# Moving the minimum and addition of an ELU from GpSimd to VectorE in a four-layer graph network kernel, with two ScalarE steps reordered

## The chip, the cores and the metric

The kernel runs on one core of a Trainium2 chip as one program with hand-written queues for the five engines: TensorE (matrix products, PE in the profile), VectorE (DVE), ScalarE (ACT), GpSimd (POOL) and SyncE (SP, which here only issues transfers). The metric is the device time of one execution in microseconds (us), lower is better. The kernel before takes 762.5 us, the median of three runs (761.76 to 762.97).

## What is computed

Four residual layers over a graph of 256 nodes with 768 features and 8192 edges. Each adds to x the result of a graph network on relu(layernorm(x)). The first is a relational network with a gate, the second and third are attention networks of two attention steps each, the fourth is a normalised sum over neighbours. The change lies in the third residual layer, the second attention network, between its two attention steps:

```python
def _L2_gnn_ref(x, edge_index, W1, att_src1, att_dst1, b1, W2, att_src2, att_dst2, b2):
    N = x.shape[0]
    loops = jnp.arange(N, dtype=edge_index.dtype)
    src = jnp.concatenate([edge_index[0], loops])
    dst = jnp.concatenate([edge_index[1], loops])
    h = jax.nn.elu(_gat_layer(x, src, dst, W1, att_src1, att_dst1, b1, concat=True))
    out = _gat_layer(h, src, dst, W2, att_src2, att_dst2, b2, concat=False)
    return out
```

`_gat_layer` multiplies x by W, forms a score per edge and head from two dot products, a softmax over the edges into each node, and sums the neighbours' rows with these weights. Here the first step has 4 heads of 512 columns (2048 in all), the second one head of 768. All products in f32 are made from a high and a low part (three matmuls each).

## The kernel before

All engines run their own queue in the order written, and meet by semaphores. The weights of all layers are one stream of 70 blocks of 128x1536 f32. For each block SyncE loads the raw block into a ring of four (`wraw`), ScalarE copies it to a rounded high part (`split_hi`, line 851, ring of three), and GpSimd subtracts to get the low part (`split_lo`, line 1181, three instructions of 128x512). SyncE loads a block once GpSimd is done with the one four before it, and ScalarE's copy waits until TensorE is done with the block three before it.

The function `heads_4` of each engine spells out the first attention step of the third layer as a list of steps, a letter and a number each:

- TensorE (line 821): `A0`..`A7` are the products with W1 (two for each head), `r` writes a head's row of scores, `t` transposes the head's weights, `o` makes the head's output (in two halves, line 795), `u0`..`u7` are the second step's product with W2, six units a step (lines 301 to 303 by a helper). The order ends `A6 t1 r2 A7 o1 u0 t2 r3 u1 o2 t3 u2 o3 u3 u4 u5 u6 u7`. `u0` waits until VectorE has read the last score (`T7`), each `o` half waits for the low part `l` of the ELU of the head before, whose PSUM bank it takes.
- ScalarE (line 1152): `W` copies a weight block (line 851), `H` stores a piece of the product (line 1036), `R` reads the row of scores and scales it (line 1042), `X` takes the exponentials (line 1049), `S` scales a head's weights (line 1056), `V` copies the transposed weights out of PSUM (line 1063), `e` is the exponential of the ELU (line 1070, two instructions) and `h` the high part of its result (line 1076).
- VectorE (line 1750): `T` reads the scores from a piece (line 1633), `G` scales them (lines 1640 and 1642), `M` takes the maxima (line 1650), `L` the leaky relu (line 1659), `C` the terms of the exponent (lines 1560 to 1562), `P` the weights and their sums (lines 1668 to 1672), `g` the ELU's last operation, max(x + bias, t) (line 1678, two instructions), `l` the low part of its result (line 1685).
- GpSimd (line 1213): `L0`..`L10` are low parts of weight blocks (three instructions each), and `t` is the middle of the ELU, t = min(exp, 1) - 1, one instruction of 128x512 that follows `e` and that `g` waits for. Its order is `L4 L5 t0 t1 L6 L7 t2 t3 L8 L9 t4 t5 L10 t6 t7`.

Each head has two ELU pairs of tiles, numbered p = 0 to 7: pairs 0 and 1 belong to head 0. `L5` is the block for `u0`, `L6` that for `u1`, and so on; the copy `W6` goes with `L6`.

The first attention network (second layer) has an ELU of its own whose minimum and addition are on VectorE already (line 1610, 128x384, in SBUF).

Of the kernel before, what the change touches and what calls it, by code (L numbers as in the profile page):

```python
# [18 lines left out]
ALU = mybir.AluOpType  # L19
# [21 lines left out]
H1, C1 = 8, 96  # L41
H2, C2W = 4, 512
# [15 lines left out]
G1A, G1B = 45, 48  # L58
G2A, G2B = 51, 59
GCN = 67  # L60
NBLK = 70
# [35 lines left out]
def build(nc, ins, out):  # L97
    ctx = ExitStack()
    with ctx:
# [90 lines left out]
        ex = alloc(four, "ex", [P, 2, 2, N])  # L190
# [39 lines left out]
        for name in """warm_ready ld_x ld_eye ld_const ld_sel ld_edge ld_q ld_bcol ld_bg qg_sum w_hi w_lo w_used chain achain pchain  # L230
                ln_var ln_std ln_h lnT lnH lnL edges_ready oh_ready src_ready oh_used counts_mm cr_ready cnt_ready nat_mm
                ones_ready colsum_mm cntT_mm mask_ready deg_ready sdeg cn_ready qT_ready qg_hi qg_lo tmp_step
                rel_hi rel_lo root_mm root_sum root_relu root_h h2_lo hg_hi hg_lo sel_ready lhs_q lhs_c0 lhs_c1 lhs_in lhs_in1 z_ready sig_ready mul_ready fold_ready red_done acc_copied qi_mm
                qi_ready qi_hi qi_lo blend_ready th_ready alpha_ready hn_ready hn_hi hn_lo hnT x_res x_ready arow1_in arow2_in brow_in
                col_done gh_hi gh_lo al_ready fin_mm lay_half gt_ready
                unit_al head_al head_row head_r02 head_lr head_ex head_p head_scaled head_tr head_pT
                out_mm elu_ex elu_t elu_g elu_hi
                al_mul rows_mm r02_ready lr_ready mx_step c2_ready ex_ready pT_mm pT_ready outn_mm uN_ready xe_ready eluN_ready gT_mm gT_hi gT_lo
                b1row_in stored""".split():
            sems[name] = ctx.enter_context(nc.semaphore(name))  # L240
        w_in = [ctx.enter_context(nc.semaphore(f"w_in{s}")) for s in range(RAW)]

        def S(name):
            return sems[name]
# [597 lines left out]
        def _(act):  # L842
# [189 lines left out]
            def heads_4(order):  # L1032

                def store(e):
                    piece_wait(act, G2A, NAT_G2A, e, None)
                    act.copy(hG[:, e % 2, e // 2 * 512:e // 2 * 512 + 512], ps[:, g2a_bank(e), :]).then_inc(S("gh_hi"), 1)

                def small(m):
                    act.wait_ge(S("head_row"), m + 1)
                    if m >= 2:  # L1040
                        act.wait_ge(S("head_lr"), m - 1)
                    act.activation(r2[:, m % 2, :], ps[:, 3, 0:N], ACT.Copy, scale=SLOPE).then_inc(S("head_r02"), 1)

                def exps(m):
                    act.wait_ge(S("head_lr"), m + 1)
                    act.wait_ge(S("c2_ready"), 5 + m)
                    for dt in range(NT):
                        w = ps[:, 2, dt * N:(dt + 1) * N]
                        i = act.activation(w, w, ACT.Exp, bias=c2[:, dt, m:m + 1])
                    i.then_inc(S("head_ex"), 1)  # L1050

                def scale(m):
                    act.wait_ge(S("head_p"), m + 1)
                    for dt in range(NT):
                        w = pN[:, m % 2, dt, :]
                        i = act.activation(w, w, ACT.Copy, scale=zG[:, dt, m:m + 1])
                    i.then_inc(S("head_scaled"), 1)

                def evict(m):
                    act.wait_ge(S("head_tr"), m + 1)  # L1060
                    if m >= 2:
                        act.wait_ge(S("out_mm"), 2 * (m - 1))
                    act.copy(pG[:, m % 2, :, :].rearrange("p s n -> p (s n)"), ps[:, 4, :]).then_inc(S("head_pT"), 1)

                def elu_exp(p):
                    act.wait_ge(S("out_mm"), p + 1)
                    if p >= 2:
                        act.wait_ge(S("elu_g"), p - 1)
                    for k in range(2):
                        i = act.activation(ex[:, p % 2, k, :], ps[:, p % 2, k * N:(k + 1) * N], ACT.Exp,  # L1070
                                           bias=bcol[:, 32 + 2 * p + k:33 + 2 * p + k])
                    i.then_inc(S("elu_ex"), 1)

                def elu_hi(p):
                    act.wait_ge(S("elu_g"), p + 1)
                    act.copy(gTH[:, 2 * p:2 * p + 2, :].rearrange("p k n -> p (k n)"), ps[:, p % 2, :])\
                       .then_inc(S("elu_hi"), 1)

                table(ACT.Exp)
                for step in order.split():  # L1080
                    {"W": lambda j: split_hi(G2A + 3 + j), "H": store, "R": small, "X": exps, "S": scale, "V": evict,
                     "e": elu_exp, "h": elu_hi}[step[0]](int(step[1:]))
# [48 lines left out]
            def load_bias(bias):  # L1131
# [17 lines left out]
            act.wait_ge(S("lay_half"), 2)  # L1149
            load_bias(ins["brow2"])  # L1150
            ln_relu(2)
            heads_4("W0 H0 H1 W1 W2 R0 H2 X0 H3 W3 S0 W4 V0 R1 H4 X1 H5 W5 S1 e0 e1 h0 h1 W6 V1 R2 H6 X2 H7 W7 S2 e2 e3 "
                    "h2 h3 W8 V2 R3 X3 W9 S3 e4 e5 V3 h4 h5 W10 e6 e7 h6 h7")
            tiles_units(G2B, 3, CT2, BY2, 6)
            attention_1(3)

# [15 lines left out]
        @block.gpsimd  # L1172
        def _(pool):
            def split_lo(i):

                if i >= NBLK:
                    return
                pool.wait_ge(S("w_hi"), i + 1)
                for v in range(3):
                    cs = slice(v * (BLK // 3), (v + 1) * (BLK // 3))  # L1180
                    m = pool.tensor_tensor(wL[:, i % SPL, cs], wraw[:, i % RAW, cs], f(wH[:, i % SPL, cs]), ALU.subtract)  # L1181
                m.then_inc(S("w_lo"), 1)

            for i in range(QG + 3, HG[0] + 5):
                split_lo(i)
            for g in range(2):
                base = g * B * CPB
                if g:
                    for i in range(HG[0] + 5, HG[1] + 5):
                        split_lo(i)  # L1190

                def folds(c, k, wait):
                    pool.wait_ge(S("mul_ready"), c + 1)
                    if wait:
                        pool.wait_ge(S("red_done"), c - FR + 1)
                    src = prod[:, k % PR, :]
                    pool.tensor_tensor(fold[:, k % FR, :], src[:, 0:CH // 2], src[:, CH // 2:CH], ALU.add)\  # L1197
                        .then_inc(S("fold_ready"), 1)

                for k in FOLDS:  # L1200
                    folds(base + k, k, k >= FR)
                with pool.Fori(1, B) as b:
                    for k in FOLDS:
                        folds(b * CPB + (base + k), k, True)

            for i in range(HG[1] + 5, G1A + 3):
                split_lo(i)

            def elu_low(p):

                pool.wait_ge(S("elu_ex"), p + 1)
                w = ex[:, p % 2, :, :].rearrange("p k n -> p (k n)")
                pool.tensor_scalar(w, w, 1.0, -1.0, ALU.min, ALU.add).then_inc(S("elu_t"), 1)  # L1213

            for i in range(G1A + 3, G2A + 3):
                if i == G1B + 2:
                    pool.wait_ge(S("c2_ready"), 3)
                if i == G2A + 2:
                    pool.wait_ge(S("pT_ready"), H1 + 2)
                split_lo(i)  # L1220
            for step in "L0 L1 L2 L3 L4 L5 t0 t1 L6 L7 t2 t3 L8 L9 t4 t5 L10 t6 t7".split():
                if step[0] == "L":
                    split_lo(G2A + 3 + int(step[1:]))
                else:
                    elu_low(int(step[1:]))
            for i in range(G2A + 14, NBLK):
                if i == GCN + 2:
                    pool.wait_ge(S("pT_ready"), H1 + 4)
                split_lo(i)
# [5 lines left out]
        def _(dve):  # L1235
            steps = [0]

            def link(ins_):

                steps[0] += 1  # L1240
                ins_.then_inc(S("chain"), 1)
                dve.wait_ge(S("chain"), steps[0])
# [60 lines left out]
            for t in range(ET):  # L1303
# [7 lines left out]
                n = (t - 4 * SHARED - 4) // 2  # L1311
# [312 lines left out]
            def heads_4(order):  # L1624
# [47 lines left out]
                    dve.reciprocal(zG[:, :, m:m + 1], zG[:, :, m:m + 1]).then_inc(S("head_p"), 1)  # L1672

                def elu(p):
                    dve.wait_ge(S("elu_t"), p + 1)
                    for k in range(2):
                        w = ps[:, p % 2, k * N:(k + 1) * N]
                        i = dve.scalar_tensor_tensor(w, w, bcol[:, 32 + 2 * p + k:33 + 2 * p + k], ex[:, p % 2, k, :],
                                                     ALU.add, ALU.max)
                    i.then_inc(S("elu_g"), 1)  # L1680
# [168 lines left out]
```

## Time and profile before

| | us |
|---|---|
| median of three runs | 762.5 |
| the profiled execution, whole | 758.4 |
| its span in the trace | 756.6 |
| PE busy | 693.9 (92%) |
| DVE busy | 488.6 (65%) |
| ACT busy | 441.3 (58%) |
| POOL busy | 493.2 (65%) |

The span is from the first to the last instruction of the trace; 1.8 us of the execution lie around it. Time points below are counted from the start of the span. The step between the two attention steps of the third layer lies at 645 to 713. The granted clock of TensorE is given as a share of its full rate of 2.4 GHz; 0.50 is 1.2 GHz.

### The profile page before, as it was taken

The numbers are of one execution on the slowest core, as the hardware profiler recorded it, in microseconds if no ns is written. First come the engines' busy times: TensorE is split into PE (matmuls) and PEld (weight loads), VectorE is DVE, ScalarE is ACT, GpSimd is POOL, SyncE is SP. The second block draws the span as 40 slices with busy tenths as digits, with TensorE's granted clock in tenths as the row PEclk, the third lists the DMA queues.
The fourth block names the chain that finished last, engine by engine and source line by source line (L and its number), as shares of the span: only waits on it lengthen the run. The fifth ranks groups of instructions, "written<-read, shape, count | busy, mean of one in ns | idle before, by whom it ended". The sixth has DMA issues, their size and how long they took to land.

```text
span 756.6 us, 12331 instructions
## 1 busy us (share of the span) xinstructions
PE 693.9 (92%) x4269; PEld 581.8 (77%) x4275; DVE 488.6 (65%) x862; ACT 441.3 (58%) x598; POOL 493.2 (65%) x389
## 2 busy tenths in 40 slices
PE   7999999979999999999889999998978999688996
PEld 3558889857777789789677777797868777588966
DVE  7982265489999953116499999924586657643363
ACT  3962444688888854554688888844443335553411
POOL 0003696699999978994889999978410627676720
PEclk9999999999999999999999999999989999999998
DMA  8031363261123114553251321055511255322101
GB/s 342 30 126 42 125 203 131 78 175 42 43 59 88 62 42 150 195 198 126 66 145 42 73 54 42 9 191 185 202 42 43 83 229 169 109 86 84 43 22 42
DMA packets 19456, 79.75 MB, mean 105 GB/s; under 512 B 3537, under 2 KB 3921, under 8 KB 19153
## 3 DMA queue, kind: packets, MB, share of 16 engines
q1 hardware_dynamic: 18832, 75.45, 31.2%
q10 hardware_dynamic: 576, 3.67, 1.2%
q8 instruction: 30, 0.49, 0.3%
q14 instruction: 18, 0.14, 0.1%
HBM read 65.74 MB, written 0.79 MB: 88 GB/s over the span
## 4 chain that ended last, share of the span: by engine, by line
PE 59%; DVE 16%; POOL 9%; issue 5%; ACT 5%; DMA 4%; SPq 2%; DVEq 0%; POOLq 0%; ACTq 0%
PE ps L301 11%; PE ps L303 11%; PE ps L302 11%; PE ps L577 8%; PE ps L594 6%; DVE prod L1428 5%; POOL wL L1181 4%; POOL fold L1197 3%; PE ps L558 2%; DMA lhs<-qgL 2%; PE ps L404 2%; DMA wraw<-in_weights 2%; ACT wH L851 2%; POOL ex L1213 2%; PE ps L604 1%
## 5 line engine op out<-in xcount | busy, mean ns | idle before, releaser
L1181 POOL TENSOR_TENSOR wL<-wraw,wH 128x512 fp32r<-128x512 f32 x201 | 258.7, 1321 | 217.4 <-ACT wH L851 188.6
L1428 DVE TENSOR_TENSOR prod<-ps,qT 128x1024 f32<-128x1024 f32 x192 | 223.1, 1216 | 10.3 <-PE ps L594 7.4
L1197 POOL TENSOR_TENSOR fold<-prod 128x512 f32<-128x512 f32 x176 | 219.3, 1284 | 15.5 <-PE ps L594 14.3
L968 ACT ACTIVATE ps<-ps 128x1024 f32<-128x1024 f32 x192 | 192.1, 1010 | 29.9 <-PE ps L577 25.9
L577 PE MATMUL ps<-sel,lhs 128*128 128x512 f32 x384 | 138.7, 444 | 17.5 <-DVE prod L1428 12.3
L851 ACT CAST wH<-wraw 128x1536 fp32r<-128x1536 f32 x70 | 103.5, 1479 | 62.8 <-PE ps L303 61.4
L594 PE MATMUL ps<-eye,fold 128*128 128x128 f32 x704 | 107.4, 276 | 2.4 <-POOL fold L1197 2.1
L594 PEld LDWEIGHTS ps<-eye,fold 128*128 128x128 f32 x704 | 87.7, 146 | 20.6 <-POOL fold L1197 2.1
L577 PEld LDWEIGHTS ps<-sel,lhs 128*128 128x128 f32 x384 | 58.4, 191 | 38.4 <-DVE prod L1428 29.2
L301 PE MATMUL ps<-wH,hTH 128*128 128x512 f32 (+1 forms) x216 | 80.5, 373 | 3.7 <-DVE hTL L1262 2.8
L303 PE MATMUL ps<-wH,hTL 128*128 128x512 f32 (+1 forms) x216 | 79.6, 368 | 0.0
L302 PE MATMUL ps<-wL,hTH 128*128 128x512 f32 (+1 forms) x216 | 79.5, 368 | 0.0
L301 PEld LDWEIGHTS ps<-wH,hTH 128*128 128x128 f32 x216 | 40.7, 188 | 12.2 <-issue 3.6
L472 PE MATMUL ps<-ohD,ohS 128*128 128x512 bf16 x122 | 42.3, 391 | 5.9 <-DVE ohD L1282 5.6
L303 PEld LDWEIGHTS ps<-wH,hTL 128*128 128x128 f32 x216 | 40.7, 188 | 7.2
L302 PEld LDWEIGHTS ps<-wL,hTH 128*128 128x128 f32 x216 | 40.7, 189 | 6.9
L1397 DVE TENSOR_TENSOR xrL<-ps,xrH 128x512 fp32r<-128x512 f32 x18 | 12.4, 688 | 50.6 <-ACT xrH L932 50.6
L301 PE MATMUL ps<-wH,gTH 128*128 128x256 f32 x132 | 39.3, 298 | 3.5 <-DVE al L1633 3.5
L303 PE MATMUL ps<-wH,gTL 128*128 128x256 f32 x132 | 38.7, 293 | 0.0
L302 PE MATMUL ps<-wL,gTH 128*128 128x256 f32 x132 | 38.5, 292 | 0.0
L473 PE MATMUL ps<-ohD,ohS 128*128 128x256 bf16 x128 | 35.6, 278 | 0.9 <-DVE ohD L1282 0.5
L604 PEld LDWEIGHTS ps<-bcol,accT 128*128 128x128 f32 x192 | 28.6, 190 | 5.3 <-ACT accT L961 1.4
(202 smaller groups left out, 1332.9 us busy)
## 6 DMA issues: line engine op xcount, KB each, us to landing
wraw<-in_weights SPq DMA_DIRECT2D x70, 768.0 KB, 4.4
lhs<-qgH SPq DMA_DIRECT2D x32, 96.0 KB, 2.8
lhs<-qgL SPq DMA_DIRECT2D x32, 96.0 KB, 2.4
lhs<-hgH SPq DMA_DIRECT2D x14, 192.0 KB, 2.7
lhs<-hgL SPq DMA_DIRECT2D x14, 192.0 KB, 3.1
arow<-in_att ACTq DMA_DIRECT2D x1, 2048.0 KB, 9.2
qT<-in_qT SPq DMA_DIRECT2D x1, 1536.0 KB, 8.3
arow<-in_att SPq DMA_DIRECT2D x2, 768.0 KB, 7.2
```

The costliest lines, as they stand in the source:

```text
L301: pe.matmul(dst, a[0], b[0], start=start, stop=False, **kw)
L302: pe.matmul(dst, a[0], b[1], start=False, stop=False, **kw)
L303: return pe.matmul(dst, a[1], b[0], start=False, stop=stop, **kw)
L472: pe.matmul(ps[:, 4 + 2 * st, :], s, oh[:, 0:512], start=start, stop=stop)
L577: m = pe.matmul(ps[:, 2 * (k % ZR) + h, :], lhs[:, par, half, ft * P:(ft + 1) * P], sel[:, h, :], start=True, stop=True)
L594: m = pe.matmul(ps[:, 6 + k // GC % 2, ft % 2 * P:(ft % 2 + 1) * P], src[:, s * P:(s + 1) * P], identity, start=half == 0 and s == 0, stop ...
L604: m = pe.matmul(ps[:, 6 + par, 256 + v * NB:256 + (v + 1) * NB], accT[:, par, v * P:(v + 1) * P], bcol[:, 48:48 + NB], start=v == 0, stop= ...
L851: act.copy(wH[:, i % SPL, :], wraw[:, i % RAW, :]).then_inc(S("w_hi"), 1)
L968: act.activation(z, z, ACT.Sigmoid).then_inc(S("sig_ready"), 1)
L1181: m = pool.tensor_tensor(wL[:, i % SPL, cs], wraw[:, i % RAW, cs], f(wH[:, i % SPL, cs]), ALU.subtract)
L1197: pool.tensor_tensor(fold[:, k % FR, :], src[:, 0:CH // 2], src[:, CH // 2:CH], ALU.add)\
L1428: dve.tensor_tensor(prod[:, k % PR, :].rearrange("p (l n) -> p l n", n=NB), banks(2 * (k % ZR), 2).rearrange("p (l n) -> p l n", n=NB), q. ...
```

## The change

GpSimd no longer does the ELU's minimum and addition; its queue holds only low parts of weight blocks. VectorE's `elu` step (`g`) now waits for `e` itself, does the minimum and addition in place in SBUF, waits for its own result, and goes on as before. In ScalarE's list, in each of the three places where a head's ELU meets the next head's start, `V` (the copy of the weights) and `R` (the row) move: for head 1 `V1 R2` go between `h0` and `h1`, ahead of `W6`; for head 2 `V2 R3` go ahead of `W8`; for head 3 `V3` goes between `h4` and `h5`.

```diff
-            heads_4("W0 H0 H1 W1 W2 R0 H2 X0 H3 W3 S0 W4 V0 R1 H4 X1 H5 W5 S1 e0 e1 h0 h1 W6 V1 R2 H6 X2 H7 W7 S2 e2 e3 "
-                    "h2 h3 W8 V2 R3 X3 W9 S3 e4 e5 V3 h4 h5 W10 e6 e7 h6 h7")
+            heads_4("W0 H0 H1 W1 W2 R0 H2 X0 H3 W3 S0 W4 V0 R1 H4 X1 H5 W5 S1 e0 e1 h0 V1 R2 h1 W6 H6 X2 H7 W7 S2 e2 e3 "
+                    "h2 h3 V2 R3 W8 X3 W9 S3 e4 e5 h4 V3 h5 W10 e6 e7 h6 h7")
...
-            def elu_low(p):
-
-                pool.wait_ge(S("elu_ex"), p + 1)
-                w = ex[:, p % 2, :, :].rearrange("p k n -> p (k n)")
-                pool.tensor_scalar(w, w, 1.0, -1.0, ALU.min, ALU.add).then_inc(S("elu_t"), 1)
-
-            for i in range(G1A + 3, G2A + 3):
+            for i in range(G1A + 3, NBLK):
...
-            for step in "L0 L1 L2 L3 L4 L5 t0 t1 L6 L7 t2 t3 L8 L9 t4 t5 L10 t6 t7".split():
-                if step[0] == "L":
-                    split_lo(G2A + 3 + int(step[1:]))
-                else:
-                    elu_low(int(step[1:]))
-            for i in range(G2A + 14, NBLK):
...
                 def elu(p):
-                    dve.wait_ge(S("elu_t"), p + 1)
+                    dve.wait_ge(S("elu_ex"), p + 1)
+                    w = ex[:, p % 2, :, :].rearrange("p k n -> p (k n)")
+                    link(dve.tensor_scalar(w, w, 1.0, -1.0, ALU.min, ALU.add))
                     for k in range(2):
                         w = ps[:, p % 2, k * N:(k + 1) * N]
                         i = dve.scalar_tensor_tensor(w, w, bcol[:, 32 + 2 * p + k:33 + 2 * p + k], ex[:, p % 2, k, :],
```

## Rows read from the trace of the kernel before

**Rows 1.** Waits, 612 to 722: engine, line, waited for; total us, times, longest.
```profile
DVE ps L1678 <- POOL ex L1213: 25.0, 8, 6.4
ACT gTH L1076 <- DVE ps L1678: 21.4, 8, 4.6
```

**Rows 2.** Chain that ended last, in order of time: start, us, what.
```profile
644.13 3.73 POOL wL L1181 x3
647.96 3.82 POOL ex L1213 x2
651.80 0.90 DVE ps L1678 x2
...
653.20 1.48 ACT wH L851
...
712.66 2.29 PE ps L404 x10
```

**Rows 3.** TensorE's timeline: start, us, line, form, [idle before <- releaser].
```profile
655.22 3.72 PE L795 MATMUL ps<-pG,hG 128*128 128x256 f32 x16 [3.14 <-ACT pG L1063]
662.44 0.39 PE L301 MATMUL ps<-wH,gTH 128*128 128x256 f32 x1 [3.50 <-DVE al L1633]
...
668.36 0.60 PE L783 MATMUL ps<-eye,pN 128*128 128x128 f32 x4
...
679.21 0.66 PE L783 MATMUL ps<-eye,pN 128*128 128x128 f32 x4 [2.08 <-ACT pN L1056]
...
687.61 3.69 PE L795 MATMUL ps<-pG,hG 128*128 128x256 f32 x16 [1.93 <-DVE gTL L1685]
690.95 0.47 PE L301 MATMUL ps<-wH,gTH 128*128 128x256 f32 x1
```

**Rows 4.** TensorE by stretch: window, length, busy (instructions), granted clock, DMA.
```profile
664.00:666.00 2.00, 2.00 (x12) 0.50 0.00 0
...
681.00:684.00 3.00, 3.00 (x16) 0.50 0.25 51
...
691.00:695.00 4.00, 4.00 (x35) 1.00 0.21 69
```

**Rows 5.** Groups by line, 612 to 722 and 570 to 583; GpSimd's timeline, 585.
```profile
L1213 POOL TENSOR_SCALAR ex<-ex 128x512 f32<-128x512 f32 x8 | 15.2, 1926 | 0.0
...
L1610 DVE TENSOR_SCALAR xe<-xe 128x384 f32<-128x384 f32 x4 | 1.4, 355 | 0.6 <-ACT xe L1105 0.6
...
585.54 7.54 POOL L1181 TENSOR_TENSOR wL<-wraw,wH 128x512 fp32r<-128x512 f32 x6 [18.45 <-ACT wH L851]
```

**Rows 6.** Timelines of VectorE and GpSimd, 628 to 636: VectorE beside weight blocks.
```profile
628.95 1.22 DVE L1561 SCALAR_TENSOR_TENSOR ms<-xs 128x2 f32<-128x2 f32 x1
...
634.52 1.28 DVE L1642 TENSOR_SCALAR ald<-al 128x2 f32<-128x2 f32 x1
...
633.23 7.52 POOL L1181 TENSOR_TENSOR wL<-wraw,wH 128x512 fp32r<-128x512 f32 x6 [3.08 <-ACT wH L851]
```

**Rows 7.** ScalarE's timeline: the ELU's exponentials, high part and a head's scaling.
```profile
644.75 1.57 ACT L1070 ACTIVATE ex<-ps,bcol 128x256 f32<-128x256 f32 x4
650.91 0.59 ACT L1076 CAST gTH<-ps 128x512 fp32r<-128x512 f32 x1 [4.59 <-DVE ps L1678]
...
678.25 0.91 ACT L1056 ACTIVATE pN<-pN,zG 128x256 f32<-128x256 f32 x2
```

**Rows 8.** VectorE's timeline, 645 to 673.
```profile
645.37 0.15 DVE L1642 TENSOR_SCALAR ald<-al 128x2 f32<-128x2 f32 x1
...
652.59 1.44 DVE L1685 TENSOR_TENSOR gTL<-ps,gTH 128x512 fp32r<-128x512 f32 x2
655.48 0.42 DVE L1650 CUSTOM_DVE_ANT_0 tmp<-ps,mask 128x256 f32<-128x256 f32 x1 [1.45 <-ACT r L1042]
...
672.81 0.42 DVE L1650 CUSTOM_DVE_ANT_0 tmp<-ps,mask 128x256 f32<-128x256 f32 x1 [1.45 <-ACT r L1042]
```

**Rows 9.** DMA issues on the page: KB each, median us to landing.
```profile
wraw<-in_weights SPq DMA_DIRECT2D x70, 768.0 KB, 4.4
```

More of the change, by code:

```diff
@@ L236, in build @@
                 unit_al head_al head_row head_r02 head_lr head_ex head_p head_scaled head_tr head_pT
-                out_mm elu_ex elu_t elu_g elu_hi
+                out_mm elu_ex elu_g elu_hi
                 al_mul rows_mm r02_ready lr_ready mx_step c2_ready ex_ready pT_mm pT_ready outn_mm uN_ready xe_ready eluN_ready gT_mm gT_hi gT_lo
@@ L1219, in _ @@
                     pool.wait_ge(S("pT_ready"), H1 + 2)
-                split_lo(i)
-            for step in "L0 L1 L2 L3 L4 L5 t0 t1 L6 L7 t2 t3 L8 L9 t4 t5 L10 t6 t7".split():
-                if step[0] == "L":
-                    split_lo(G2A + 3 + int(step[1:]))
-                else:
-                    elu_low(int(step[1:]))
-            for i in range(G2A + 14, NBLK):
                 if i == GCN + 2:
```

## The prediction

> **What bounds the kernel now.** I first read the waits of the stage that the change touches: VectorE waits 25.0 us in eight pieces for GpSimd's part of the ELU, and ScalarE 21.4 us for VectorE's part that follows [rows 1]. Idle time of such engines counts only where TensorE waits too, so the chain that ended last comes next. GpSimd's part is on it: behind a weight block of 3.73 us come two ELU instructions of 3.82 us together, then VectorE's max, then a weight copy on ScalarE [rows 2]. Last, TensorE's timeline from the end of product A7 on: it stands still four times, 3.14 us ahead of `o1` (for the copy `V1`), 3.50 ahead of `u0` (for VectorE's last score, `T7`), 2.08 ahead of `t3` (for the scaling `S3`) and 1.93 ahead of `o3` (for the low part `l`) [rows 3], 10.65 us in all. After two of these pauses the granted clock falls to 0.50, the 1.2 GHz level [rows 4]; what that costs I take from `u0`, which needs 5.92 us from 662.44 to `t2` at 668.36, while from `u3` at 690.95 to 712.66 five such steps take 21.71, 4.34 each [rows 2, 3]: 1.6 a stretch, which at half speed lasts twice that. So TensorE loses some 14 us between 652 and 688, and no step of this stage can gain more. From 690.95 on it is the bound.
>
> **What leaves and what comes, by itself.** Eight GpSimd instructions of 1.926 us go [rows 5]. Eight on VectorE come. The same operation on 128x384 in SBUF takes 0.355 us there, four times, while GpSimd stood idle for 18.45 us [rows 5]; by columns 512 are 0.47, and as part of it is a fixed cost I take 0.42. The wait for its own result adds some 0.05.
>
> What no row shows is how this operation fares beside GpSimd at work, and it will start beside a weight block. The nearest rows are VectorE's small operations in SBUF beside such blocks: six GpSimd instructions run from 633.23 to 640.75, 1.25 each, so that the first ends near 634.48 and the second near 635.74; a TENSOR_SCALAR of VectorE that begins at 634.52 ends at 635.80, just behind the second, after 1.28 us [rows 6], while the same line takes 0.15 at 645.37 [rows 8]; an operation of two inputs took 1.22 [rows 6]. So the ends are no wait (0.42) and a wait to the end of the running GpSimd instruction (up to 1.28, then 0.42). I take the second, because one of the rows is the same kind of instruction. GpSimd's next instruction is then 0.42 later.
>
> The Trainium skill's page "SBUF — State Buffer" (section "Who interferes with whom") calls this pair of ports an exclusive lock: the one that comes second is fully blocked for the whole instruction, and tensor_scalar is among the operations that take it. It speaks against putting this step on VectorE while GpSimd streams blocks; by it the sum is the one with the wait, by its absence the gain is some 3 us larger. The rows agree for operations of 128x2, and no run here shows it at 128x512. The page "GPSIMD Engine Reference" (section "Engine selection") says that one-input operations run at roughly line rate on GpSimd, by which the swap would bring next to nothing on its own; the trace disagrees, 1.926 us against 0.355 for three quarters of the columns.
>
> **Pairs 0 and 1.** ScalarE's exponentials are done at 645.53 and 646.32 [rows 7], VectorE is free at 645.52 [rows 8]. Today GpSimd starts on them only at 647.96, after its block [rows 2]. Now VectorE's first waits to the block's second boundary, 646.65 (644.13 and two of 1.26), and ends at 647.07; the max adds 0.90 [rows 2]: 648.0. The second waits for the block's last instruction, pushed to 648.33: 648.75, then 649.65, against 652.70 today. ScalarE does `h0` in 0.59 [rows 7], then `V1` and `R2`, whose inputs have been there since `t1` and `r2` ended at about 648, so they cost nothing more than their 0.9 us: `R2` ends at 649.5, `h1` at 650.3, `W6` at 651.8. VectorE's `l0 l1` end at 650.95. `M2`, which today waits 1.45 us for the row and starts at 655.48 [rows 8], starts at 651.0.
>
> `o1` can now start when `A7` ends, at 652.08: all of its 3.14 is gone. From `M2` to `u0` today's path takes 6.96 (655.48 to 662.44), with the same block beside it as before; so `u0` starts at 657.96. `o1` ends at 655.8, so 2.2 of the 3.50 stay: 1.3 gained. Today a pause of 2.08 was followed by a half-clock stretch and one of 1.93 was not [rows 3, 4]; I keep one stretch here.
>
> **Pairs 2 and 3.** `P2`, `S2` and the exponentials come 4.5 earlier and end near 659.3. GpSimd's block for `W7` runs from about 657.1 to 660.9; with two small operations of `G3` before it VectorE's turn comes as late as 660.9, so the max of pair 2 ends at 662.2, that of pair 3 (GpSimd idle) at 663.5, and `h3` at 664.1. `u0` with its slow stretch ends at 663.9, `t2` at 664.35. So `V2` ends at 664.9 and `R3` at 665.3: here the move of `V2 R3` ahead of `W8` takes one copy of 1.48 [rows 2] off the path. `M3` goes from 672.81 [rows 8] to 665.4, and `S3`, which ends at 679.16 [rows 7], to 671.7. TensorE meanwhile does `r3`, `u1` to 669.05 and `o2` to 672.5: the 2.08 ahead of `t3` are gone, and with the pause the second slow stretch, 1.6.
>
> **Pairs 4 and 5.** The exponentials end at 672.5 and 673.3, beside the block of `W9` (671.0 to 674.8). With a wait to its boundary each, the max operations end at 674.85 and 676.5, `l4` at 677.1, `l5` at 677.8. `u2`, at full clock, ends at 677.3, and `o3` starts there; its second half, which needs `l5`, comes 1.7 later. The 1.93 are gone.
>
> **What is moved past what.** `W6`, `W8` and with them their GpSimd blocks now stand behind `V` and `R`. Relative to their copies they are 1 us later, in time they are earlier: the block of `W8` ends near 670.6 and is first needed by `u3` at 680.7; that of `W6` ends at 655.6 and is needed by `u1` at 664.7. The cover is thus 9 us; without it each us of delay would be on the path. The ring's transfers of 4.4 us [rows 9] are issued when a block four earlier is done, so they move forward with the blocks. ScalarE now waits at `V2` for `t2` with `W8` and `X3` queued behind it; `X3` needs `M3`, which needs `R3`, so it loses nothing. VectorE waits for `e` where it waited for GpSimd, with the same work behind it. Pairs 6 and 7 lie beside `u3` to `u5` and are needed by the later units only: free today, and still.
>
> **The sum.** 3.14 + 1.3 + 2.08 + 1.93 + 1.6 = 10.05, and the replay says the same: `o3` from 687.61 to 677.3, 10.3. Then the five units and all behind them move as they are. Call it 10.2: the span goes from 756.6 to 746.4, the profiled execution from 758.4 to 748.2. The median of the runs lies 4.1 above the profiled execution; I take the same microseconds off it: 762.5 - 10.2 = 752.3.
>
> **The rivals.**
> - No half-clock stretch after `u0`'s shorter pause: then `u0` ends 1.6 earlier, the next wait is `V2`'s for `h3`, and `l4` sets `o3` at 676.4: gain 11.2, 751.3. For it: the pause of 1.93 without a fall; against: that of 2.08 with one.
> - VectorE doesn't wait for GpSimd at all. Then the first two max operations end at 646.9 and 648.2, `M2` starts at 649.7, `u0` at 656.6 after 0.85 of pause, no slow stretch, `o3` at 674.4: gain 13.2, 749.3. Against it: the waits of 1.28 and 1.22 [rows 6].
> - VectorE gets its turn only when the whole block is done: pair 1's max ends at 650.5, `u0` starts at 658.75, `o3` at 679.1: gain 8.5, 754.0. Against it: the operation at 634.52 got in between the second and the third of six [rows 6].
> - The gain is hidden: `o1` comes earlier, but `T7`, and so `u0`, hangs on something else, and the pause only moves: 762.5. Against it: `M2` waits for ScalarE's row alone, which moves by 4.5.
> - Slower, by the clock: the half-clock stretch after `u0` doesn't end after 3.2 us but lasts as long as products alternate with transposes, to `u3` and beyond. Half of its length is lost; from about 24 us on (the 1.6 and all of the 10.2 are lost) the change costs time; 30 us give 765.7. For it: `u0` and `u2` both fell to 1.2 GHz after a pause; against: both came back by the end of the step, and the clock was 1.00 from 691 on [rows 4].
>
> **How the numbers follow.** Forecast 0.40; no slow stretch 0.22; no port wait 0.08; wait for whole blocks, or another wait of that size, 0.18; hidden 0.07; slower 0.05. The range from 749.0 to 755.5 takes in the first four but for some 0.07 of the fourth's less favourable end, about 0.81. 0.2% is 1.5 us, about what a measurement of this kernel can tell from no change. Faster 0.88, same 0.07, slower 0.05.
>
> **What would show it.** Right: eight VectorE instructions on `ex` of 0.4 to 1.7 us, `V1` before 650, no pause ahead of `o1` and `t3`, one of about 2 us ahead of `u0`, `o3` near 677, and after it the same 25 us to the end of `u7`. Wrong: VectorE operations of 2 us and more on `ex`, a pause ahead of `u1` or `u3` for a GpSimd block, or more half-clock stretches than one.

## The result and the profile after

The changed kernel takes 753.4 us (median of six runs) against 762.8 us for the kernel before (also six; three of them gave the 762.5 that was known beforehand): 9.4 us less, ratio 0.9899, 95% interval 0.9872 to 0.9925. The forecast was 752.3 us.

The waits on GpSimd are gone. This is the view of [rows 1] after the change (engine, line, waited for; total us, times, longest):

```profile
ACT gTH L1076 <- DVE ps L1667: 7.4, 7, 1.6
...
DVE ex L1664 <- ACT ex L1070: 4.4, 4, 2.3
```

VectorE now waits 4.4 us in all for the exponentials where it waited 25.0 for GpSimd, and ScalarE 7.4 for VectorE instead of 21.4. TensorE's timeline, as in [rows 3]:

```profile
655.47 3.62 PE L795 MATMUL ps<-pG,hG 128*128 128x256 f32 x16
662.31 0.58 PE L301 MATMUL ps<-wH,gTH 128*128 128x256 f32 x1 [3.22 <-DVE al L1620]
669.43 0.60 PE L783 MATMUL ps<-eye,pN 128*128 128x128 f32 x4
...
679.29 0.66 PE L783 MATMUL ps<-eye,pN 128*128 128x128 f32 x4 [1.09 <-ACT pN L1056]
684.40 3.69 PE L795 MATMUL ps<-pG,hG 128*128 128x256 f32 x16 [0.17 <-DVE gTL L1674]
```

Of the four pauses the one ahead of `o1` (3.14 before) is gone, the one ahead of `u0` stays at 3.22 (3.50), `t3` waits 1.09 (2.08) and `o3` 0.17 (1.93).

The two traces can't be compared by the clock on the wall: the first exponential of the ELU, ahead of which nothing was changed, starts at 648.27 in this trace and at 644.75 in that of before [rows 7]. So distances from that exponential are used here and for all experiments. `u0` starts 14.04 after it (17.69 before), `o3` 36.13 (42.86), and `u7` ends 61.02 after it (67.75 before; its end is taken as the start of the matmuls of line 404 behind it in TensorE's timeline, 712.50 in the trace of before). That is 6.7 us gained up to `o3`, where 10.3 were forecast, and the same 6.7 to the end of the stage. VectorE's and GpSimd's timelines show where the rest went:

```profile
649.22 1.26 DVE L1664 TENSOR_SCALAR ex<-ex 128x512 f32<-128x512 f32 x1 [0.17 <-ACT ex L1070]
...
651.31 0.59 DVE L1664 TENSOR_SCALAR ex<-ex 128x512 f32<-128x512 f32 x1
...
654.09 0.41 DVE L1637 CUSTOM_DVE_ANT_0 tmp<-ps,mask 128x256 f32<-128x256 f32 x1
...
655.56 0.65 DVE L1547 TENSOR_TENSOR xs<-mx,al 128x2 f32<-128x2 f32 x1
656.24 1.19 DVE L1548 SCALAR_TENSOR_TENSOR ms<-xs 128x2 f32<-128x2 f32 x1
657.46 1.19 DVE L1549 TENSOR_TENSOR c<-ald,ms 128x2 f32<-128x2 f32 x1
...
670.98 0.42 DVE L1637 CUSTOM_DVE_ANT_0 tmp<-ps,mask 128x256 f32<-128x256 f32 x1 [2.99 <-ACT r L1042]
...
672.46 1.23 DVE L1547 TENSOR_TENSOR xs<-mx,al 128x2 f32<-128x2 f32 x1
673.72 1.20 DVE L1548 SCALAR_TENSOR_TENSOR ms<-xs 128x2 f32<-128x2 f32 x1
674.96 1.19 DVE L1549 TENSOR_TENSOR c<-ald,ms 128x2 f32<-128x2 f32 x1
```

```profile
654.90 3.73 POOL L1181 TENSOR_TENSOR wL<-wraw,wH 128x512 fp32r<-128x512 f32 x3 [3.28 <-ACT wH L851]
...
672.38 3.74 POOL L1181 TENSOR_TENSOR wL<-wraw,wH 128x512 fp32r<-128x512 f32 x3 [6.95 <-ACT wH L851]
```

The three small operations of `C2` (lines 1547 to 1549) lie wholly beside GpSimd's block and end with its three instructions: 3.1 us, from 655.56 to 658.65. `C3` takes 3.7 us the same way. And TensorE by stretch, as in [rows 4], shows a longer stretch at 1.2 GHz (granted clock 0.50; a slow stretch below):

```profile
662.00:664.00 2.00, 1.69 (x8) 0.50 0.11 43
664.00:666.00 2.00, 2.00 (x11) 0.50 0.00 0
666.00:668.00 2.00, 2.00 (x11) 0.50 0.75 224
668.00:670.00 2.00, 2.00 (x18) 0.87 0.41 169
```

`u0` therefore takes 7.12 us to `t2` (5.92 before, 4.34 at full clock).

### The profile page after: what moved, and what is told of

The parts are those of the page before. It is cut to its first block, busy times and chain, and to the rows that moved or that the text cites. A ratio compares the mean times of both kernels' runs of the same rounds, so it can differ in the third digit from the quotient of the medians.

```text
span 751.8 us, 12329 instructions
## 1 busy us (share of the span) xinstructions
PE 695.0 (92%) x4269; PEld 583.8 (78%) x4275; DVE 498.9 (66%) x870; ACT 441.5 (59%) x598; POOL 478.7 (64%) x381
## 4 chain that ended last, share of the span: by engine, by line
PE 63%; DVE 19%; POOL 5%; issue 5%; ACT 5%; DMA 1%; SPq 1%; DVEq 0%; POOLq 0%; ACTq 0%
PE ps L301 12%; PE ps L303 12%; PE ps L302 12%; PE ps L577 8%; PE ps L594 6%; DVE prod L1415 6%; POOL fold L1197 3%; PE ps L472 2%; PE ps L558 2%; POOL wL L1181 2%; PE ps L404 2%; ACT ps L968 2%; PE ps L604 1%; PE ps L473 1%; ACT wH L851 1%
## 5 line engine op out<-in xcount | busy, mean ns | idle before, releaser
L577 PEld LDWEIGHTS ps<-sel,lhs 128*128 128x128 f32 x384 | 58.7, 192 | 37.2 <-DVE prod L1415 29.7
```

Of the source, the lines that this page charges most:

```text
L577: m = pe.matmul(ps[:, 2 * (k % ZR) + h, :], lhs[:, par, half, ft * P:(ft + 1) * P], sel[:, h, :], start=True, stop=True)
```

## The experiments

The question was which part of the change brings the gain, and what took the 3.6 us by which this stage fell short of the forecast. Each kernel is timed beside the kernel before on the same chip. In the table e0 is the start of the first exponential of the ELU in the kernel's trace, and the next columns count from it.

| kernel | e0 | `u0` starts | `u0` to `t2` | `o3` starts | `u7` ends | median us | ratio to before (95%) |
|---|---|---|---|---|---|---|---|
| before | 644.75 | 17.69 | 5.92 | 42.86 | 67.75 | 759.0, 760.8 | 1 |
| changed, first trace | 648.27 | 14.04 | 7.12 | 36.13 | 61.02 | 753.4 | 0.9899 (0.9872 to 0.9925) |
| a1 changed, again | 646.31 | 14.06 | 5.71 | 34.76 | 59.66 | 749.9 | 0.9878 (0.9845 to 0.991) |
| a2 orders alone | 646.11 | 17.41 | 7.09 | 43.22 | 69.79 | 762.0 | 1.004 (1.0017 to 1.0063) |
| a3 ELU alone | 648.64 | 14.34 | 7.09 | 35.48 | 60.38 | 753.3 | 0.9899 (0.9868 to 0.9929) |
| a4 changed, blocks later | 645.63 | 11.58 | 4.38 | 29.27 | 54.07 | 745.6 | 0.982 (0.9795 to 0.9845) |
| b1 changed, pause filled | 647.81 | 14.05 | 4.38 | 33.38 | 58.26 | 749.5 | 0.9845 (0.9819 to 0.9872) |
| b3 GpSimd's ELU, blocks later | 647.15 | 14.97 | 4.38 | 37.59 | 65.71 | 759.1 | 0.9965 (0.9937 to 0.9993) |

The kernel before took 759.0 us beside the a kernels and 760.8 beside the b kernels. b2, in which the exponential itself moves, is not in the table. Each row rests on one trace of its kernel.

**The changed kernel again (a1).** No edit.

> The changed kernel itself, again, as the measure for the three kernels beside it. Six runs gave 753.4 us against 762.8 (ratio 0.990). Expected 752 to 755. In its first trace `u0` began 14.0 us after the first exponential of the ELU (17.7 in the kernel before), `o3` 36.1 after it (42.9 before). All experiments are read by these two distances, since the time up to the first exponential, which no change here touches, differed by 3.5 us between two traces.

The median is 749.9 us, below the 752 to 755 expected; but the kernel before took 759.0 this time, so the gain is 9.2 us again. In its trace

```profile
660.37 0.58 PE L301 MATMUL ps<-wH,gTH 128*128 128x256 f32 x1 [3.25 <-DVE al L1620]
666.08 0.60 PE L783 MATMUL ps<-eye,pN 128*128 128x128 f32 x4
```

`u0` comes as expected, but the slow stretch is shorter: `u0` to `t2` is 5.71 instead of 7.12, and `o3` is 1.4 us earlier for it. So a difference of 1.4 us between two traces of one kernel can be the clock alone.

**ScalarE's order alone (a2).** The kernel before with one edit (the part of ScalarE's list that differs is shown, as in all experiments):

```diff
-W5 S1 e0 e1 h0 h1 W6 V1 R2 H6 X2 H7 W7 S2 e2 e3 h2 h3 W8 V2 R3 X3 W9 S3 e4 e5 V3 h4 h5 W10
+W5 S1 e0 e1 h0 V1 R2 h1 W6 H6 X2 H7 W7 S2 e2 e3 h2 h3 V2 R3 W8 X3 W9 S3 e4 e5 h4 V3 h5 W10
```

> The kernel before with ScalarE's new order alone; GpSimd keeps its part of the ELU. Theory A (the gain comes from the ELU no longer waiting behind GpSimd's blocks, the orders only pass it on): `V1` no longer waits for `h1 W6`, so `o1` starts when `A7` ends, but `M2` still waits for `l1`, 1.5 us earlier than before; `u0` 16.2 after the first exponential, `o3` 40 after it, 2.6 us gained, ratio 0.9965. Theory B (the orders bring the gain, GpSimd's part was hidden): ratio 0.990 as with the whole change.

It is slower than the kernel before by 0.4%: ratio 1.004, interval 1.0017 to 1.0063. Both theories missed: theory B had 1% gained, theory A 2.6 us. TensorE and VectorE in its trace:

```profile
654.78 3.69 PE L795 MATMUL ps<-pG,hG 128*128 128x256 f32 x16 [1.35 <-DVE gTL L1685]
663.52 0.58 PE L301 MATMUL ps<-wH,gTH 128*128 128x256 f32 x1 [5.04 <-DVE al L1633]
...
689.33 5.38 PE L795 MATMUL ps<-pG,hG 128*128 128x256 f32 x16 [3.49 <-DVE gTL L1685]
```

```profile
656.78 0.63 DVE L1560 TENSOR_TENSOR xs<-mx,al 128x2 f32<-128x2 f32 x1
657.44 1.19 DVE L1561 SCALAR_TENSOR_TENSOR ms<-xs 128x2 f32<-128x2 f32 x1
658.67 1.19 DVE L1562 TENSOR_TENSOR c<-ald,ms 128x2 f32<-128x2 f32 x1
```

`o1` waits 1.35 instead of 3.14, for the low part `l`, where theory A had it start without a wait. `M2` starts 9.20 us after the first exponential, 1.5 earlier than before, as theory A had it; but `u0` starts at 17.41, only 0.3 earlier. The row comes earlier, so `C2` begins earlier against GpSimd's block, and its third operation, which took 0.17 behind the block in the kernel before, now takes 1.19 beside it. `C3` does the same (1.23, 1.20, 1.19). What the order gains for `M` is lost again in `C`, and the half clock costs more: `u0` to `t2` takes 7.09 instead of 5.92, and `o3`, behind a pause of 3.49 instead of 1.93, takes 5.38 instead of 3.69, while the slow stretch that followed `t3` before doesn't come.

**The ELU alone (a3).** The changed kernel with ScalarE's list of before (the diff of a2 the other way round).

> The changed kernel with ScalarE's old order: VectorE does the minimum and addition, `V` and `R` stand behind the weight copies as before. Theory A: `M2` starts 7.5 us after the first exponential (5.8 with the whole change, 10.7 before), `u0` 15.7, `o3` 38.2: some 4.7 of the 6.7 us in this stretch stay, ratio 0.9925. Theory B: ratio 1.000.

Ratio 0.9899, as with the whole change in its first timing. `o3` comes 35.48 after the first exponential:

```profile
684.12 3.69 PE L795 MATMUL ps<-pG,hG 128*128 128x256 f32 x16 [0.17 <-DVE gTL L1674]
```

The two traces of the changed kernel with its new order have 36.13 and 34.76, the first with a slow stretch of the same length. Theory B falls. Theory A has the cause right and the split wrong: it gave the order 2.0 us of the stage, and no gain from it shows there. In time the two lie 3.4 us apart beside each other (753.3 against 749.9), with intervals that overlap; runs of like mean granted clock don't differ that way (a3 751.1 us at 0.984, a1 751.3 and 751.9 at 0.983; a3 753.2 to 753.7 at 0.977, a1 754.7 at 0.976). `M3` starts 24.0 us after the first exponential here and 22.7 in the first trace with the new order. But here `C3` is

```profile
674.09 0.33 DVE L1547 TENSOR_TENSOR xs<-mx,al 128x2 f32<-128x2 f32 x1
674.46 1.21 DVE L1548 SCALAR_TENSOR_TENSOR ms<-xs 128x2 f32<-128x2 f32 x1
675.70 0.16 DVE L1549 TENSOR_TENSOR c<-ald,ms 128x2 f32<-128x2 f32 x1
```

and takes 1.8 us, with its third operation behind the block, against 3.7 in the changed kernel. So `t3` starts 30.4 after the first exponential, between the 31.0 and 29.7 of the two traces of the changed kernel.

**Weight copies later (a4).** The changed kernel with

```diff
-R2 h1 W6 H6 X2 H7 W7 S2 e2 e3 h2 h3 V2 R3 W8 X3 W9 S3 e4 e5 h4 V3 h5 W10 e6
+R2 h1 H6 X2 H7 W6 S2 e2 e3 W7 h2 h3 V2 R3 X3 W8 S3 e4 e5 h4 V3 h5 W9 W10 e6
```

> The changed kernel with ScalarE's weight copies moved so that GpSimd's blocks don't run beside VectorE's three small operations `C2` and `C3`: `W6` behind `H7`, `W7` behind `e3`, `W8` behind `X3`, `W9 W10` behind `h5`. Theory A1 (what the forecast missed is mostly port waits: `C2` took 3.1 us and `C3` 3.7 where three operations take 0.6 beside an idle GpSimd): `C2` and `C3` take under 1 us each, `u0` begins 11.7 after the first exponential, `t3` doesn't wait, `o3` under 33; 3 to 5 us less than the changed kernel, 749 to 750. Theory A2 (it is the half-clock stretch alone): the distances to `u0` and `t3` shrink, but as long as `u0` comes after a pause it takes 7 us and the time is within 1 us of the changed kernel.

745.6 us, ratio 0.982 (0.9795 to 0.9845): 4.3 us less than the changed kernel beside it, as theory A1 had it (its 749 to 750 us are 3 to 5 less than the first timing, 753.4). VectorE, GpSimd and TensorE:

```profile
652.92 0.15 DVE L1547 TENSOR_TENSOR xs<-mx,al 128x2 f32<-128x2 f32 x1
653.11 0.16 DVE L1548 SCALAR_TENSOR_TENSOR ms<-xs 128x2 f32<-128x2 f32 x1
653.31 0.16 DVE L1549 TENSOR_TENSOR c<-ald,ms 128x2 f32<-128x2 f32 x1
```

```profile
656.33 7.87 POOL L1181 TENSOR_TENSOR wL<-wraw,wH 128x512 fp32r<-128x512 f32 x6 [7.35 <-ACT wH L851]
```

```profile
657.21 0.39 PE L301 MATMUL ps<-wH,gTH 128*128 128x256 f32 x1 [0.81 <-DVE al L1620]
661.59 0.60 PE L783 MATMUL ps<-eye,pN 128*128 128x128 f32 x4
...
670.20 0.60 PE L783 MATMUL ps<-eye,pN 128*128 128x128 f32 x4
...
674.90 3.61 PE L795 MATMUL ps<-pG,hG 128*128 128x256 f32 x16
```

With GpSimd idle, the same three operations take 0.55 us in all. `u0` comes 11.58 after the first exponential (11.7 expected) with a pause of 0.81, its step takes 4.38, `t3` and `o3` don't wait. `M2` starts 5.82 after the first exponential in this trace and in the first one of the changed kernel, so the 2.5 us by which `u0` is earlier are `C2`'s waits beside GpSimd's block, and they lie ahead of the slow stretch. Theory A2 doesn't survive as the whole cause. With the pause gone the slow stretch went too, so behind `u0` this run can't separate the two; b1 does.

**The pause filled (b1).** The changed kernel with ten extra products, whose results nobody reads, between `o1` and `u0`:

```diff
+                def fill(n):
+                    keep_warm(n, 4)
...
-A7 o1 u0 t2
+A7 o1 k10 u0 t2
```

> The changed kernel with ten extra products of 512 columns (0.23 us each at full clock), written to a free PSUM bank between `o1` and `u0`, so that TensorE doesn't stand still there; everything else stays, the pause ahead of `u0` was 3.25 us. Theory C1 (the half-clock stretch that follows comes from the pause): `u0` starts at the same 14.0 us after the first exponential, the step from `u0` to `t2` takes 4.4 us instead of 5.7 to 7.1, and 1.3 to 2.7 us are gained, ratio to the kernel before 0.984 to 0.987. Theory C2 (the clock falls because of the products themselves, whatever goes ahead): the step stays at 5.7 or more, the time as in the changed kernel (0.988).

```profile
658.26 2.67 PE L404 MATMUL ps<-cntS,ones 128*128 128x512 f32 x10
661.86 0.39 PE L301 MATMUL ps<-wH,gTH 128*128 128x256 f32 x1 [0.93 <-DVE al L1623]
666.24 0.60 PE L783 MATMUL ps<-eye,pN 128*128 128x128 f32 x4
```

`u0` starts where it did (14.05), and its step takes 4.38: no fall of the clock. `o3` comes 1.4 and 2.8 us earlier than in the two traces of the changed kernel. Theory C2 falls, as far as one trace can show it. Between this kernel and a4, neither of which has the slow stretch, `o3` still moves by 4.1 us (33.38 to 29.27): so the waits of `C2` and `C3` beside GpSimd's blocks are the larger part of what a4 gains, and the slow stretch the smaller. By the ratios, 0.9845 against 0.9878, b1's own gain is within the intervals and not shown in time.

**All copies later (b2).** The kernel a4 with `W5` moved too:

```diff
-X1 H5 W5 S1 e0 e1 h0 V1
+X1 H5 S1 e0 e1 W5 h0 V1
```

> The kernel with the later weight copies, and `W5` too behind the first two exponentials. In it TensorE still waited 0.8 us ahead of `u0` and nowhere else from `o1` to the end of `u7`. Theory A1: the row of head 2 comes 1 us earlier, the pause goes, `u0` starts 16.2 us after `o0` instead of 17.0; 0.8 us less, 744 to 746. If something else sets `u0` (the score of the last piece, the stored piece `H7`), the pause stays and so does the time.

745.2 us, ratio 0.9786 (0.9758 to 0.9813), the lowest of all and within the 744 to 746 expected. Here the exponential itself moved, so the distances count from `o0`, which starts at 641.95:

```profile
654.56 3.62 PE L795 MATMUL ps<-pG,hG 128*128 128x256 f32 x16
662.29 0.60 PE L783 MATMUL ps<-eye,pN 128*128 128x128 f32 x4
...
675.61 3.61 PE L795 MATMUL ps<-pG,hG 128*128 128x256 f32 x16
```

`t2` starts 20.3 us after `o0` (21.4 in a4), `o3` 33.7 (34.7 in a4, 48.3 before), and TensorE waits nowhere from `o1` to the end of `u7`. The pause is gone with the earlier row, as theory A1 had it. Beside a4 the gain of 1.0 us in the trace is not shown in time: the two were timed in different sessions and their intervals overlap.

**GpSimd's ELU with the copies later (b3).** The kernel before with ScalarE's list of a4 and

```diff
-L5 t0 t1 L6 L7 t2 t3 L8 L9 t4 t5 L10 t6 t7
+L5 t0 t1 L6 t2 t3 L7 L8 t4 t5 L9 L10 t6 t7
```

> The kernel before (ELU on GpSimd) with ScalarE's new order and the later weight copies; GpSimd's order follows them: L5 t0 t1 L6 t2 t3 L7 L8 t4 t5 L9 L10 t6 t7. Theory A1 (two separate costs: the ELU's wait for GpSimd, and the small operations' wait for the ports): `C2` and `C3` take 0.6 us each, but the ELU still starts behind a block; `u0` 15.1 after the first exponential, `o3` 38.6 (42.9 before, 34.8 with the change, 29.3 with the change and later blocks), 4 us gained, ratio 0.9945. A rival (once the blocks are out of the way GpSimd does the ELU as well): ratio 0.985 or below.

759.1 us, ratio 0.9965 (0.9937 to 0.9993): 1.6 us gained, where theory A1 had 4 and the rival 11 or more. `u0` at 14.97 is as theory A1 gave it (15.1), `o3` at 37.59 a little earlier (38.6). `C2` takes 0.55 us here too. Of the 5.3 us gained at `o3` only 2.0 are left at the end of `u7`:

```profile
684.74 5.20 PE L795 MATMUL ps<-pG,hG 128*128 128x256 f32 x16 [3.48 <-DVE gTL L1685]
...
704.23 0.36 PE L301 MATMUL ps<-wH,gTH 128*128 128x256 f32 x1 [1.49 <-POOL wL L1181]
```

`o3` waits 3.48 for the ELU and runs through a slow stretch, and a later unit waits 1.49 for a GpSimd block that stands behind the ELU instructions. So the two costs are separate: with the copies in the same places the ELU on VectorE is still worth about 1.5% (a4's 0.982 against 0.9965). GpSimd's ELU still stands behind the blocks `L5`, `L6` and `L8` here; an order with `t` ahead of them was not tried, so it is not shown that GpSimd can't do better.

## Why the prediction came out right, and which of its steps did not

**The time** was 753.4 us in a range of 749.0 to 755.5, 9.4 us gained where 10.2 were forecast. The stage that the forecast worked out gave less, 6.7 and 8.1 us up to `o3` in two traces. That the time came within 1.1 us of the forecast is therefore in part luck. Three of the forecast's own signs of being right did not come: `t3` still waits (1.09), the pause ahead of `u0` is 3.22 and not about 2, and `o3` comes 36.13 after the first exponential where 677 would have been 32.3. The two traced executions themselves lie only 4.8 us apart (758.4 and 753.6), as the later one reached the first exponential 3.5 us later. The rest of the gain is the clock elsewhere and run by run, as far as the runs show it: beside a1, runs of both kernels with a mean granted clock of 0.983 or 0.984 took 758.2 to 759.4 us before and 751.3 to 751.9 after, some 7 us apart, while three of six runs after had 0.985 or more (748.3 us), which none of the sixteen before had. Why the changed kernel's clock falls less often was not settled; b1 shows only that one such stretch hangs on one pause.

**Where the 3.6 us went.** Counted from the first exponential, the forecast has `u0` at 13.2, and it came at 14.04: 0.8 us, worked out below. The slow stretch took 1.2 us more than forecast (7.12 against 5.92), `t3` waited 1.1 and `o3` 0.2 where the forecast had nothing. The last 0.3 are small differences on TensorE.

**The ELU's own steps were right.** VectorE's operation took 1.23 to 1.38 us in the first pair of each head and 0.59 to 0.61 in the second, beside a block, as with the forecast's wait to the end of the running GpSimd instruction. The last max of pair 1 ended 4.55 after the first exponential (4.9 forecast), `V1` began 3.65 after it (3.85), `M2` 5.82 (6.25), and `o1` doesn't wait. The rival without a wait falls by the same rows, and so does the one that waits for whole blocks; the one that hides the gain falls with `u0`, which came 3.7 us earlier. How long the operation takes beside an idle GpSimd, 0.42 by estimate, b2 shows, where GpSimd is idle until 649.84:

```profile
647.77 0.43 DVE L1664 TENSOR_SCALAR ex<-ex 128x512 f32<-128x512 f32 x1 [0.20 <-ACT ex L1070]
649.84 3.80 POOL L1181 TENSOR_TENSOR wL<-wraw,wH 128x512 fp32r<-128x512 f32 x3 [6.48 <-ACT wH L851]
```

The Trainium skill's page "SBUF — State Buffer" (section "Who interferes with whom") has such an operation of VectorE fully blocked while a GpSimd instruction that came first runs; at 128x512 the trace agrees, 1.26 us against 0.43. It also names operations with two inputs in SBUF, which those of `C` are; here too the trace agrees, 1.19 to 1.23 us beside a block against 0.15 to 0.17.

**The step that failed: "From `M2` to `u0` today's path takes 6.96 (655.48 to 662.44), with the same block beside it as before; so `u0` starts at 657.96."** It took 8.22, 1.26 more. These are GpSimd's block and the third operation of `C2` in the trace of before:

```profile
654.76 3.73 POOL L1181 TENSOR_TENSOR wL<-wraw,wH 128x512 fp32r<-128x512 f32 x3 [2.99 <-ACT wH L851]
658.54 0.17 DVE L1562 TENSOR_TENSOR c<-ald,ms 128x2 f32<-128x2 f32 x1
```

The block began 0.7 us ahead of `M2` [rows 8] and ended at 658.49, so that the third operation came just behind it and took 0.17. After, the block begins 0.8 us behind `M2`, and all three fall beside it: 3.1 us instead of 1.75. The forecast had the price in its rows (1.22 us for an operation of two inputs, [rows 6]). It moved `M2` by 4.5 us and took the waits that lie in the path along as a constant, though they hang on the phase against GpSimd. a4 shows the price of these waits, 2.5 us up to `u0`. As `M2` itself came 0.4 us earlier than forecast, `u0` was late by 0.8.

**The move of `V2 R3` was mis-sized.** The forecast took a weight copy off the path there. In a2 the orders alone gain nothing, and a3 does no worse in the stage without them, for the same reason: with the new order `M3` comes earlier and runs into the whole block of `W8`, and `C3` takes 3.7 us instead of 1.8. So `t3` kept a pause of 1.09, which the forecast had at nothing.

**The slow stretch after `u0`** was kept, as the likeliest case had it, but at 1.6 us; it cost 2.8 and 1.4 in two traces (7.12 and 5.71 against 4.34). The second one, ahead of `u2`, went as forecast. The rival in which it lasts for most of the stage did not come.

## What to carry to other kernels

A wait that lies in a chain only because another engine is at work beside it is no constant: when a step is moved, its phase against the other engine has to be worked out anew, operation by operation, also for operations of two columns. Here three operations of 0.16 us cost up to 3.7 on the path, and moving the long GpSimd work by a few microseconds, off the moments at which VectorE does them, gave another 4.3 us on top of the change. And an order that hands a result on earlier is worth something only if what follows it can use the time.

## What the runs showed of the hardware that was not expected

The granted clock fell during the pause itself, not only after work began: in the first trace of the changed kernel TensorE stood still from 659.1 to 662.3, and the share from 660 to 662 was

```profile
660.00:662.00 2.00, 0.00 (x0) 0.92 0.83 319
```

and 0.50 from 662 on. Of two traces of the same kernel with pauses of 3.22 and 3.25 us at the same place one lost 2.8 us to it and the other 1.4. With the pause cut to 0.93 us by extra products (b1) and to 0.81 (a4) the step ran at full clock. The length of the pause alone doesn't settle it: in b3

```profile
662.12 0.39 PE L301 MATMUL ps<-wH,gTH 128*128 128x256 f32 x1 [2.59 <-DVE al L1633]
```

`u0` came after a pause of 2.59 and its step ran at full clock (4.38), while in the kernel before a pause of 2.08, ahead of `t3`, was followed by a slow stretch [rows 3, 4]. What decides between them stays open.

A VectorE operation that gets in between two of GpSimd's instructions delayed GpSimd by less than its own length, and by less than the 0.42 us of the forecast: the block with two of the ELU's operations in it took 3.96 us (first trace, from 647.66), the one beside the small operations 3.73, so 0.1 for each.
